# A two-layer graph network kernel: attribute split inside the placing loop, two transposes in one bank, batch norm by column, node stores in halves

## The chip, the cores and the metric

One core of a Trainium2 chip runs the whole program in one launch. The metric is the device time of that launch in microseconds (us), the median over several runs.

## The reference

50,000 nodes with 256 features, 25,000 edges sorted by destination, 20 attributes per edge. Cut to what is computed:

```python
# layer 0
filt = silu(edge_attr @ Wf1 + bf1) @ Wf2 + bf2
msg = x[dst] * filt
agg = segment_sum(msg, src, num_segments=N)
h = silu(agg @ Wu1 + bu1) @ Wu2 + bu2
mean, var = h.mean(0), h.var(0)
x = layernorm(x + x + gamma * (h - mean) * rsqrt(var + eps) + beta)
# layer 1
e = relu((x[dst] - x[src]) @ theta_w.T + theta_b + x[src] @ phi_w.T + phi_b)
out = where(isfinite(m), m, 0) with m = segment_max(e, dst, N)
x = layernorm(x + out)
```

## The kernel before

Each engine has its own hand-written program, and semaphores tie them together. Edges come in 49 tiles of 512 (four groups of 128), nodes in 97 full tiles of 128 partitions by four rows of 1 KB each, and a tail of 84 partitions. The loops are written with `pipeline(engine, count, unroll, stages)` (line 53): one step of it runs every stage for the tile that is the stage's lag behind the step. The first lag + unroll steps and the last ones are straight code; what is between is a hardware loop with `unroll` steps in a turn, in which an address or a semaphore's value that depends on the tile comes from a register.

The stages of the program, with their stretches in the span:

- **Set-up** (0 to 12 us): POOL clears tables, among them the zero-padded attributes `attr_s` (L440) and the payload table `pay` (L443); SP loads. DVE turns the sort keys into digits (L1043, L1044).
- **Counting** (12 to 87 us): a counting sort of the edges by their source. For each tile DVE writes one-hot rows of a digit (L1074) and PE adds them up (L583). Beside it ACT and POOL split all attributes of the launch into three bf16 parts: ACT casts (L873, 560 columns at a time, seven pieces for each of three parts), POOL subtracts what the cast kept (L470, 14 subtracts). The parts lie in `attr_p`, 120 columns per group (the trace calls it layer_all).
- **Placing** (88 to 482 us): for each tile PE transposes the digit rows into `high_bank` (`high_rows`, L615) and the attributes into `attr_bank` (`attr_rows`, L623), computes the edge filter (`filter_in` L641, `filter_out` L654), adds the tile to the table of counts (`update_table`, L583) and reads each edge's place out of it (`look_up`, L675 to L678). ACT copies the transposes out of PSUM (`high_copy` L886, `attr_copy` L890), casts the high part of the table (`table_high` L913), applies the silu (L903) and lays out the payload (L918). DVE forms the low part of the table (`read_table`, L1143), finds places and adds the bias to the filter (`filter_rows`, L1166, which counts the semaphore `filt`). POOL scatters filter and payload to the sorted table (L483, four indirect DMAs per tile). `attr_bank` is the first half of bank 4, which is also `filt_bank[1]`, so `attr_rows` waits for `filt` of the tile before, and the second half of `filter_out` waits for `attr_t` of a later tile.
- **Layer 0** (496 to 946 us): per tile SP loads sorted edges, POOL gathers node rows (L491), PE runs the update (L734, L745), ACT squares, DVE adds up values and squares in `acc_d` and `acc_q` and counts `stats`.
- **Batch norm** (946 to 966 us): PE sums `acc_d` and `acc_q` over the partitions with a matrix of ones (L767), so that mean, variance, scale and shift stand in all 128 partitions; DVE works on 128x256 tiles (L1278 to L1298).
- **Nodes** (952 to 1488 us): per node tile SP loads x (`load_nodes`, L407), POOL gathers the node's summed row with four indirect DMAs (`gather_nodes`, L532), PE adds x, the shift and the scaled row in PSUM (L780, L784), DVE and ACT do the layer norm. SP stores the result twice (`store_nodes`, L414): to `x1_tab`, from which layer 1 gathers, and to `out`, each one DMA of 512 KB. Six slots of buffers are used in turn; a slot is free when `nd_out` has counted its two stores. The first time that a slot is used, POOL clears it (L527), as the gather skips nodes without a row.
- **Layer 1** (1496 to 2261 us): per edge tile SP loads edges (L395, L396), POOL gathers from `x1_tab` (L491) and scatters the last rows of segments into `out` (L504). Before its first gather POOL waits for all node stores.

## Time and profile before

| | |
|---|---|
| time, median of 3 runs | 2263.7 us (2263.64 to 2263.76) |
| the profiled execution | 2262.5 us |
| its span | 2260.8 us |
| busy: PE, DVE, POOL, ACT | 1819.1, 1571.4, 1405.7, 1053.8 us |
| granted TensorE clock, mean | 0.942 |
| DMA | 353.14 MB, mean 156 GB/s |
| node stores to `x1_tab`, to `out`, from issue to landing | 3.6 us, 4.8 us |

The span is the time between the first and the last recorded instruction. Busy shares are means over stages that have different limits, so each stage is read by itself. The trace names tiles by the buffer they lie in: `attr_s` is node_x_all, `attr_p` and `node_d` are layer_all, the one-hot rows are msg_hot, `x1_tab` is x_tab.

### The profile page before, as it was taken

To read this page: it belongs to the slowest core of one execution; us is meant where nothing else is said; L and a number is where in the kernel's file an instruction comes from. 1 tells how busy PE (TensorE), PEld (TensorE's weight loads), DVE (VectorE), ACT (ScalarE), POOL (GpSimd) and SP (SyncE) were. 2 spreads that over 40 slices of the span, in tenths; PEclk is the share of its full clock that TensorE was granted. 3 is DMA by queue.
4 is the path that set the end of the run, shared out by engine and by line. 5 is a ranking of instruction groups with operands and counts; after the bars stand their busy time and mean duration, and the time that the engine had idled before them with its cause. 6 is when DMAs were issued, how large, how long until landed. Compare 5 with 4: busy or idle time off the path is not lost.

```text
span 2260.8 us, 34057 instructions
## 1 busy us (share of the span) xinstructions
PE 1819.1 (80%) x8258; PEld 1140.6 (50%) x8275; DVE 1571.4 (70%) x4955; ACT 1053.8 (47%) x2235; POOL 1405.7 (62%) x1422
## 2 busy tenths in 40 slices
PE   4899999968999999777787778747777777776774
PEld 3688888855666666533333333324444444444442
DVE  9977777757999998778888888835544444444443
ACT  4133333323434343357777777744444444444443
POOL 7044444455544444277777777747777777777775
PEclk7999999988999999989999999978899889999897
DMA  3011111135666566269999999943333333333332
GB/s 85 13 71 66 66 61 71 64 109 167 189 177 191 171 185 216 80 220 327 346 338 342 337 341 342 344 145 81 79 87 93 93 94 97 98 98 97 101 98 67
DMA packets 242254, 353.14 MB, mean 156 GB/s; under 512 B 109491, under 2 KB 167599, under 8 KB 242086
## 3 DMA queue, kind: packets, MB, share of 16 engines
q1 hardware_dynamic: 149686, 183.15, 25.7%
q0 software_dynamic: 65856, 141.45, 19.8%
q10 hardware_dynamic: 26672, 28.09, 3.7%
q8 instruction: 15, 0.25, 0.0%
q14 instruction: 25, 0.20, 0.0%
HBM read 210.72 MB, written 180.47 MB: 173 GB/s over the span
## 4 chain that ended last, share of the span: by engine, by line
POOL 26%; PE 19%; issue 18%; DVE 18%; DMA 12%; ACT 5%; POOLq 1%; DVEq 1%; SPq 0%; ACTq 0%
POOL gathered_all L491 8%; POOL out_dram L504 6%; POOL node_x_all L491 6%; POOL layer_all L532 5%; PE bank L654 5%; DMA layer_all<-d_sorted,node_i 5%; DMA gathered_all<-in_x_dram,ends_i 3%; DVE layer_all L1253 3%; PE bank L821 2%; PE bank L823 2%; DMA out_dram<-node_x_all 2%; PE bank L583 2%; PE bank L745 1%; PE bank L734 1%; DVE stats L1340 1%
## 5 line engine op out<-in xcount | busy, mean ns | idle before, releaser
L532 POOL DMA_INDIRECT layer_all<-d_sorted,node_i x392 | 391.5, 999 | 123.9 <-issue 106.6
L483 POOL DMA_INDIRECT sorted<-pay_t,place_i x196 | 192.9, 984 | 250.1 <-issue 191.9
L491 POOL DMA_INDIRECT gathered_all<-in_x_dram,ends_i x196 | 206.1, 1051 | 219.0 <-DVE ends_i L1189 167.0
L784 PE MATMUL bank<-layer_all,ident 128*128 128x512 f32 x392 | 198.3, 629 | 103.2 <-DVE layer_all L1329 103.2
L981 ACT ACTIVATE node_x_all<-bank,neg,inv 128x256 f32<-128x256 f32 x392 | 224.6, 573 | 56.6 <-DVE neg L1360 56.1
L491 POOL DMA_INDIRECT gathered_all<-x_tab,ends_i x196 | 188.5, 962 | 83.7 <-issue 54.8
L504 POOL DMA_INDIRECT out_dram<-layer_all,tail_i x196 | 195.6, 998 | 66.3 <-issue 58.2
L983 ACT ACTIVATE layer_all<-bank,neg,inv 128x256 f32<-128x256 f32 x392 | 225.8, 576 | 0.0
L491 POOL DMA_INDIRECT node_x_all<-x_tab,ends_i x196 | 185.2, 945 | 59.7 <-issue 58.5
L821 PE MATMUL bank<-h_xt,w_dst 128*128 128x512 f32 x392 | 215.4, 633 | 0.3 <-ACT h_xt L1014 0.3
L780 PE MATMUL bank<-node_x_all,ident 128*128 128x512 f32 x392 | 202.2, 598 | 13.2 <-DVE shift_b L1298 12.2
L823 PE MATMUL bank<-h_xt,w_src 128*128 128x512 f32 x392 | 205.0, 605 | 0.0
L1329 DVE SCALAR_TENSOR_TENSOR layer_all<-layer_all,node_i,bank 128x256 f32<-128x256 f32 x392 | 162.1, 476 | 47.4 <-DMA layer_all<-d_sorted,node_i 46.8
L654 PE MATMUL bank<-wf_s,h_xt 128*128 128x256 f32 x784 | 181.3, 385 | 7.2 <-issue 7.1
L745 PE MATMUL bank<-wu_s,layer_all 128*128 128x256 f32 x784 | 183.0, 387 | 2.1 <-ACT layer_all L948 1.6
L784 PEld LDWEIGHTS bank<-layer_all,ident 128*128 128x128 f32 x392 | 67.9, 192 | 230.4 <-DVE layer_all L1329 179.5
L948 ACT ACTIVATE layer_all<-bank,cols 128x512 f32<-128x512 f32 x98 | 67.4, 687 | 242.3 <-PE bank L734 242.3
L734 PE MATMUL bank<-layer_all,wu_s 128*128 128x512 f32 x392 | 180.3, 603 | 0.0
L1414 DVE TENSOR_TENSOR_SCAN layer_all<-same_row,layer_all,bank 128x512 f32<-128x512 f32 x96 | 122.7, 1280 | 82.1 <-PE bank L823 80.4
L1197 DVE TENSOR_TENSOR goes_on<-edge,next_key 128x4 bf16<-128x4 f32 x98 | 15.4, 157 | 230.5 <-DMA out_dram<-layer_all,tail_i 230.5
L802 PE MATMUL bank<-ident,gathered_all 128*128 128x128 f32 x392 | 59.5, 301 | 129.6 <-DMA node_x_all<-x_tab,ends_i 129.5
L745 PEld LDWEIGHTS bank<-wu_s,layer_all 128*128 128x128 f32 x784 | 146.3, 191 | 30.8 <-ACT layer_all L948 5.5
(188 smaller groups left out, 3791.6 us busy)
## 6 DMA issues: line engine op xcount, KB each, us to landing
node_x_all<-in_x_dram SPq DMA_DIRECT2D x97, 512.0 KB
x_tab<-layer_all SPq DMA_DIRECT2D x97, 512.0 KB, 3.6
out_dram<-node_x_all SPq DMA_DIRECT2D x97, 512.0 KB, 4.8
edge<-sorted SPq DMA_DIRECT2D x49, 520.0 KB, 4.2
d_sorted<-layer_all ACTq DMA_DIRECT2D x49, 512.0 KB, 3.3
layer_all<-d_sorted,node_i POOLq DMA_INDIRECT x392
sorted<-pay_t,place_i POOLq DMA_INDIRECT x196, 2.4
gathered_all<-in_x_dram,ends_i POOLq DMA_INDIRECT x196
```

What stands on the lines that cost most here:

```text
L491: pool.indirect_dma_start(out=to[:, g, :], out_offset=None, in_=table, in_offset=bass.IndirectOffsetOnAxis(ap=idx[g], axis=0)).then_inc(do ...
L504: pool.indirect_dma_start(out=out, out_offset=bass.IndirectOffsetOnAxis(ap=tail_i[:, t.slot(4), g:g + 1].bitcast(U32), axis=0), in_=sq[:, ...
L532: pool.indirect_dma_start(out=node_d[0:rows, s, j, :], out_offset=None, in_=d_sorted, in_offset=bass.IndirectOffsetOnAxis(ap=node_i[0:rows ...
L654: mm = pe.matmul(filt_bank[j][:, (g % 2) * D:(g % 2 + 1) * D], h1[:, t.slot(2), c, g * P:(g + 1) * P], wf2_s[:, c, :], start=(c == 0), sto ...
L734: mm = pe.matmul(bank[o][:, :], wu1_s[:, c, o * P:(o + 1) * P], agg[:, s, c, :], start=(c == 0), stop=(c == KC - 1))
L745: mm = pe.matmul(bank[2 + j][:, (g % 2) * D:(g % 2 + 1) * D], zt[:, s, c, g * P:(g + 1) * P], wu2_s[:, c, :], start=(c == 0), stop=(c == K ...
L780: pe.matmul(z[i], ident2[0:rows, 0:rows], node_x[0:rows, s, 2 * i:2 * i + 2, :].rearrange("p a d -> p (a d)"), start=False, stop=False)
L784: pe.matmul(z[i], ident[0:rows, 0:rows], node_d[0:rows, s, 2 * i:2 * i + 2, :].rearrange("p a d -> p (a d)"), start=False, stop=True).then ...
L821: pe.matmul(bank[5 + o][:, :], w_dst[:, c, o * P:(o + 1) * P], xt2[:, s, c, :], start=(c == 0), stop=False)
L823: mm = pe.matmul(bank[5 + o][:, :], w_src[:, c, o * P:(o + 1) * P], xt[:, s, c, :], start=False, stop=(c == KC - 1))
L981: act.activation(node_x[0:rows, s, j, :], z(j, rows), ACT.Identity, scale=inv[0:rows, s, 1, j:j + 1], bias=neg[0:rows, s, 1, j:j + 1])
L983: mm = act.activation(node_d[0:rows, s, j, :], z(j, rows), ACT.Identity, scale=inv[0:rows, s, 0, j:j + 1], bias=neg[0:rows, s, 0, j:j + 1])
```

## The change

1. **Set-up.** POOL clears only the last 88 of the 196 columns of `attr_s` and only the constant columns of `pay`, and a small new buffer `attr_c` of four slots.
2. **Attribute split per tile.** The split before placing is gone. In the placing loop ACT casts a tile's attributes three times into `attr_c` (128x4x60, 4x40, 4x20) and POOL subtracts twice (128x80). PE's transposes read `attr_c` at fixed addresses. `attr_bank` is now the second half of bank 1, whose first half is `high_bank`; the waits of `attr_rows` on `filt` and of `filter_out` on `attr_t` are gone, `high_rows` waits for `attr_t`, and ACT's `high_copy` waits for `attr_bank`.
3. **Order and unrolling.** On ACT the order of a step is silu, table's high part, digit rows, attributes, payload, casts. PE, ACT and POOL unroll four steps in place of two; DVE still two. The copies of the layer 1 weights (`weights_out`) move into ACT's pipeline.
4. **Batch norm by column.** DVE adds the squares over the groups, PE sums each feature into one PSUM column, DVE works on 128 partitions by 2 to 4 columns, and PE spreads scale and shift out again. `stats` counts twice per tile, so that `acc_d` is summed while `acc_q` is still being added.
5. **Node gathers** without the six clearings.
6. **Node stores in halves**: each 512 KB store becomes two of 256 KB (128 partitions by 2 KB), the first of them issued when half of the tile is normalized. The stores to `out` of the last six tiles count a semaphore of their own, for which POOL waits only after its first four gathers of layer 1, and SP issues layer 1's first eight edge loads ahead of the last two tiles' stores.

```diff
         def store_nodes(t, rows=P, r=R):
             s = t.slot(SLOTS)
-            sp.wait_ge(nd["rows"], 2 * (t.n + 1))
-            for table, norm in ((x1_tab, node_d), (out, node_x)):
-                to = node_tiles(table)[t.n] if rows == P else table[NN * P * R:N, :].rearrange("(p r) d -> p r d", r=R)
-                sp.dma_start(to, norm[0:rows, s, 0:r, :]).then_inc(nd_out[s], 16)
-        pipeline(sp, NN + 1, SLOTS, [(SLOTS - 1, node_stage(store_nodes)), (0, node_stage(load_nodes))])
-        sp.wait_ge(s_placed1, 1)
-        pipeline(sp, NT, 4, [(0, load_edges(1, l1))])
+            for i in range(2):
+                sp.wait_ge(nd["rows"], 2 * t.n + i + 1)
+                for table, norm in ((x1_tab, node_d), (out, node_x)):
+                    to = node_tiles(table)[t.n] if rows == P else table[NN * P * R:N, :].rearrange("(p r) d -> p r d", r=R)
+                    at_end = table is out and t.k is None and t.n > NN - SLOTS
+                    sp.dma_start(to[:, 2 * i:2 * i + 2, :], norm[0:rows, s, 2 * i:2 * i + 2, :]).then_inc(
+                        s_out_end if at_end else nd_out[s], 16)
+        def first_edges(t):
+            if t.k is None and t.n == NN - 2:
+                sp.wait_ge(s_placed1, 1)
+                for c in range(4):
+                    load_edges(1, l1)(Tile(c))
+        pipeline(sp, NN + 1, SLOTS, [(SLOTS - 1, node_stage(store_nodes)), (0, node_stage(load_nodes)),
+                                     (SLOTS - 1, first_edges)])
+        pipeline(sp, NT, 4, [(0, lambda t: None if t.k is None and t.n < 4 else load_edges(1, l1)(t))])
...
+        pool.memset(attr_s[:, REST:COLS, :], 0.0).then_inc(s_const, 1)
...
-        pool.memset(pay[:, :, :, :], 0.0).then_inc(s_const, 1)
+        pool.memset(pay[:, 0, :, 1], 0.0)
+        pool.memset(pay[:, :, :, W1 - 1], 0.0).then_inc(s_const, 1)
...
+        pool.memset(attr_c[:, :, :, G * len(PAIRS):P], 0.0).then_inc(s_const, 1)
...
-        for j in range(2):
-            for q in range(SPLITS):
-                pool.wait_ge(sort_s[0]["attr_cast"], j * SPLITS + q + 1)
+        pool.wait_ge(s_attr_in, 48)
+        def attr_rest(j):
+            def body(t):
+                so = sort_s[0]
+                at = attr_s[:, bass.ds(t.n * SUB, SUB), :]
+                pool.wait_ge(so["attr_cast"], 2 * t.n + j + 1)
                 pool.nop(nofuse=True)
-                pool.tensor_tensor(attr_s[:, q * CH:(q + 1) * CH, :], attr_s[:, q * CH:(q + 1) * CH, :],
-                                   attr_p[:, q * CH:(q + 1) * CH, (0, 3)[j], :],
-                                   ALU.subtract).then_inc(sort_s[0]["attr_left"], 1)
+                pool.tensor_tensor(at, at, attr_c[:, t.slot(4), :, (0, 3)[j] * G:((0, 3)[j] + 1) * G],
+                                   ALU.subtract).then_inc(so["attr_left"], 1)
+            return body
...
-        pipeline(pool, NT, 2, [(0, scatter_payload(0, sort_s[0], sorted0))])
+        pipeline(pool, NT, 4, [(1, attr_rest(1)), (0, attr_rest(0)), (5, scatter_payload(0, sort_s[0], sorted0))])
...
         def gather_nodes(t, rows=P, r=R):
             s = t.slot(SLOTS)
-            wait(pool, nd_out[s], 32 * t.turn(SLOTS))
+            wait(pool, nd_out[s], 64 * t.turn(SLOTS))
             pool.nop(nofuse=True)
-            if t.k is None and t.c < SLOTS:
-                pool.memset(node_d[:, s, :, :], 0.0).then_inc(nd["cleared"], 1)
-                pool.wait_ge(nd["cleared"], t.c + 1)
             pool.wait_ge(nd["index"], t.n + 1)
...
+            if t.k is None and t.c == 0:
+                pool.wait_ge(s_out_end, 32 * SLOTS)
+                pool.nop(nofuse=True)
...
-            pool.wait_ge(nd_out[s], 32 * ((NN + 1 + SLOTS - 1 - s) // SLOTS))
+            pool.wait_ge(nd_out[s], 64 * ((NN + 1 + SLOTS - 1 - s) // SLOTS) - 32)
...
-    attr_bank = bank[4][:, 0:TE // 2].bitcast(BF16)
+    attr_bank = bank[1][:, TE // 2:TE].bitcast(BF16)
...
                 wait(pe, so["high_ready"], t.n)
+                if a == 0:
+                    wait(pe, so["attr_t"], t.n)
                 for g in range(SUB):
                     mm = pe.transpose(high_bank[:, g * P:(g + 1) * P],
                                       row_digit_b[:, bass.ds(t.n * SUB + g, 1)].to_broadcast([P, P]), ident_b[:, :])
                 mm.then_inc(so["high_bank"], 1)
             def attr_rows(t):
-                wait(pe, so["attr_t"], t.n)
-                wait(pe, so["filt"], 2 * (t.n - 1))
+                pe.wait_ge(so["attr_c"], t.n + 1)
                 for g in range(SUB):
-                    mm = pe.transpose(attr_bank[0:G * len(PAIRS), g * P:(g + 1) * P],
-                                      attr_p[:, bass.ds(t.n * SUB + g, 1), :, :].rearrange("p a k g -> p (a k g)"),
-                                      ident_b[:, :])
+                    mm = pe.transpose(attr_bank[:, g * P:(g + 1) * P], attr_c[:, t.slot(4), g, :], ident_b[:, :])
...
                 for j in range(2):
                     wait(pe, so["filt"], 2 * (t.n - 1) + j + 1)
-                    if j == 1:
-                        wait(pe, so["attr_t"], t.n + 2, NT)
...
-                pipeline(pe, NT, 2, [(2, filter_out), (1, filter_in), (2, update_table), (2, look_up), (0, high_rows),
+                pe.wait_ge(s_const, 13)
+                pipeline(pe, NT, 4, [(2, filter_out), (1, filter_in), (2, update_table), (2, look_up), (0, high_rows),
                                      (0, attr_rows), (1, base_in), (1, last_rows_in)])
...
-        pe.wait_ge(L["stats"], NT)
+        def column_sum(to, rows, first, last):
+            for c in range(KC):
+                for g in range(first, last):
+                    mm = pe.matmul(to[:, c:c + 1], rows(g)[:, c * P:(c + 1) * P], ones[:, 0:1],
+                                   start=(g == first), stop=(g == last - 1))
+            return mm
         pe.wait_ge(s_order, 3)
-        for j, acc in enumerate((acc_d, acc_q)):
-            for g in range(SUB):
-                mm = pe.matmul(bank[7][:, j * D:(j + 1) * D], ones[:, 0:P], acc[:, g, :],
-                               start=(g == 0), stop=(g == SUB - 1))
+        pe.wait_ge(L["stats"], 2 * NT - 1)
+        column_sum(bank[7][:, 0:KC], lambda g: acc_d[:, g, :], 0, SUB)
+        pe.wait_ge(s_bn, BN_SQUARES)
+        column_sum(bank[7][:, KC:2 * KC], lambda g: bn_sum[:, :], 0, 1).then_inc(s_sum, 1)
+        pe.wait_ge(s_bn, BN_SCALE)
+        for c in range(KC):
+            mm = pe.matmul(scale_row[:, c * P:(c + 1) * P], bn_col[:, 4, c:c + 1].to_broadcast([P, P]), ident[:, :],
+                           start=True, stop=True)
         mm.then_inc(s_sum, 1)
...
+            def attr_cast(j):
+                first, last = ((0, 3), (3, 5), (5, 6))[j]
+                def body(t):
+                    if j == 0:
+                        wait(act, so["attr_bank"], t.n - 3)
+                    else:
+                        act.wait_ge(so["attr_left"], 2 * t.n + j)
+                    to = attr_c[:, t.slot(4), :, first * G:last * G].rearrange("p s (k g) -> p s k g", g=G)
+                    at = attr_s[:, bass.ds(t.n * SUB, SUB), :].rearrange("p s (k g) -> p s k g", k=1)
+                    act.nop(nofuse=True)
+                    act.copy(to, at.to_broadcast([P, SUB, last - first, G])).then_inc(
+                        so["attr_c" if j == 2 else "attr_cast"], 1)
+                return body
...
             if a == 0:
-                pipeline(act, NT, 2, [(2, table_high), (2, lay_out), (1, silu_h1), (0, high_copy), (0, attr_copy),
-                                      (1, last_rows_out)])
+                pipeline(act, NT, 4, [(3, weights_out), (4, silu_h1), (4, table_high), (3, high_copy), (3, attr_copy),
+                                      (5, lay_out), (4, last_rows_out), (2, attr_cast(2)), (1, attr_cast(1)), (0, attr_cast(0))])
...
+        bn(dve.tensor_reduce(bn_sum[:, :], acc_q.rearrange("p g d -> p d g"), mybir.AxisListType.X, ALU.add))
...
+        mean, sd_of, scale, left = bn_col[:, 0, :], bn_col[:, 3, :], bn_col[:, 4, :], bn_col[:, 5, :]
+        bn(dve.tensor_scalar(bn_col[:, 0:2, :].rearrange("p j c -> p (j c)"), bank[7][:, 0:2 * KC], 1.0 / N, None,
+                             ALU.mult))
+        bn(dve.tensor_tensor(bn_col[:, 2, :], mean, mean, ALU.mult))
...
         dve.wait_ge(s_bn_sd, 1)
...
+        bn(dve.reciprocal(left, sd_of))
+        bn(dve.tensor_tensor(scale, left, cols[:, 5, :], ALU.mult))
...
+        bn(dve.tensor_tensor(left, mean, scale, ALU.mult))
+        bn(dve.tensor_tensor(left, cols[:, 6, :], left, ALU.subtract))
         for j in range(3):
-            bn(dve.tensor_copy(shift_parts[:, j, :], bn_shift[:, :]))
+            bn(dve.tensor_copy(shift_parts[:, :, j], left))
             if j < 2:
-                bn(dve.tensor_tensor(bn_shift[:, :], bn_shift[:, :], shift_parts[:, j, :], ALU.subtract))
...
+        dve.wait_ge(s_sum, 3)
+        bn(dve.tensor_copy(shift_b[:, :, :], bank[7][0:3, D:2 * D].rearrange("p (a d) -> p a d", a=1).to_broadcast(
+            [3, 2, D])))
```

PE in the placing loop, one step's transposes before the filter. L615 is the digit rows, L623 the attributes, L654 the filter's second matmul; "ISA" is an instruction that sets a register. Before:

```order
L615 MATMUL bank<-ident_b,row_digit_b 128x128
L623 ISA
L623 MATMUL bank<-ident_b,layer_all 120x128
L623 ISA
L623 MATMUL bank<-ident_b,layer_all 120x128
L623 ISA
L623 MATMUL bank<-ident_b,layer_all 120x128
L623 ISA
L623 MATMUL bank<-ident_b,layer_all 120x128
L647 REGISTER_ALU
L654 MATMUL bank<-wf_s,h_xt 128x256 x4
```

The same place in the changed kernel, where L629 is the digit rows, L636 the attributes and L666 the filter:

```order
L629 MATMUL bank<-ident_b,row_digit_b 128x128
L634 REGISTER_ALU
L636 MATMUL bank<-ident_b,attr_c 128x128 x4
L661 REGISTER_ALU
L666 MATMUL bank<-wf_s,h_xt 128x256 x8
```

The four attribute transposes follow one another without an instruction between them, and the filter's groups of four are no longer parted by a wait.

ACT in the placing loop, one step before (the silu is L903):

```order
L886 COPY row_line<-bank 128x512
L890 COPY attr_t<-bank 120x512
L913 CAST tab_hi<-bank 128x392
L918 ISA
L918 COPY pay_t<-pay 128x4x4
L902 ISA
L903 ACTIVATE h_xt<-bank,cols 128x512
```

One step after (the silu is L940, the high part L950, the casts L931):

```order
L940 ACTIVATE h_xt<-bank,cols 128x512
L950 CAST tab_hi<-bank 128x392
L901 COPY row_line<-bank 128x512
L905 COPY attr_t<-bank 128x512
L957 ISA
L957 COPY pay_t<-pay 128x4x4
L927 REGISTER_ALU
L931 COPY attr_c<-node_x_all 128x4x20
L927 ISA
L931 COPY attr_c<-node_x_all 128x4x40
L931 ISA
L931 COPY attr_c<-node_x_all 128x4x60
```

The high part of the table is now cast ahead of the digit rows, and three casts have been added at the end of the step.

SP near the end of the node stage, after the change: stores of tile 95, edge loads of layer 1, the last two tiles' stores (the piece with four pairs of loads is shown by one pair).

```order
L413 DMA x_tab<-layer_all 128x512
L413 DMA out_dram<-node_x_all 128x512
L392 DMA edge<-sorted 128x4x4
L393 DMA next_key<-sorted 128x4x1
```

Before, these loads stood behind the last store.

## Rows read from the trace of the kernel before

**Rows 1.** Windows: stretch, length, busy of PE, PEld, DVE, ACT, POOL, clock, DMA share, GB/s.

```profile
160.00:400.00 240.00, 230.61 (x1784) 202.46 (x1783) 180.28 (x688) 87.83 (x177) 115.81 (x118) 1.00 0.18 65
1000.00:1460.00 460.00, 365.79 (x868) 145.45 (x882) 389.98 (x1669) 348.18 (x792) 351.41 (x353) 0.99 0.97 339
1228.00:1232.00 4.00, 3.06 (x9) 1.04 (x7) 2.80 (x15) 1.97 (x6) 3.08 (x4) 1.00 1.01 394
```

**Rows 2.** Timeline of set-up: start, length, engine, line, operation, [idle before it <-releaser].

```profile
4.72 4.49 DVE L1043 TENSOR_SCALAR part_i<-key_i 128x196 int32<-128x196 int32 x1 [1.07 <-DMA key_i<-in_src_dram]
7.70 1.39 POOL L443 MEMSET pay<- 128x1568 f32 x1
9.13 0.44 DVE L1044 TENSOR_SCALAR part_i<-key_i 128x196 int32<-128x196 int32 x1
```

**Rows 3.** Timeline of counting, DVE, POOL and ACT.

```profile
28.10 0.69 DVE L1074 TENSOR_TENSOR msg_hot<-iota_b,twice 128x1024 bf16<-128x1024 bf16 x1 [0.18 <-PE bank L583]
28.18 23.23 POOL L470 TENSOR_TENSOR node_x_all<-node_x_all,layer_all 128x560 f32<-128x560 f32 x14
41.52 0.66 ACT L873 CAST layer_all<-node_x_all 128x560 bf16<-128x560 f32 x1 [0.51 <-POOL node_x_all L470]
58.26 0.69 DVE L1074 TENSOR_TENSOR msg_hot<-iota_b,twice 128x1024 bf16<-128x1024 bf16 x1
69.80 0.71 DVE L1074 TENSOR_TENSOR msg_hot<-iota_b,twice 128x1024 bf16<-128x1024 bf16 x1
```

**Rows 4.** Timeline of placing on PE, at 433 to 451 us and at its end.

```profile
433.44 0.67 PE L623 MATMUL bank<-ident_b,layer_all 128*120 128x128 bf16 x4 [0.33 <-DVE pay_t L1166]
434.44 3.71 PE L654 MATMUL bank<-wf_s,h_xt 128*128 128x256 f32 x16 [0.34 <-issue]
442.12 3.69 PE L654 MATMUL bank<-wf_s,h_xt 128*128 128x256 f32 x16
450.68 3.72 PE L654 MATMUL bank<-wf_s,h_xt 128*128 128x256 f32 x16 [0.34 <-issue]
466.52 3.69 PE L654 MATMUL bank<-wf_s,h_xt 128*128 128x256 f32 x16
473.92 3.67 PE L654 MATMUL bank<-wf_s,h_xt 128*128 128x256 f32 x16
```

**Rows 5.** One group by line, 160 to 400 us: count, busy, mean ns, idle before.

```profile
L1143 DVE TENSOR_TENSOR tab_lo<-bank,tab_hi 128x392 bf16<-128x392 f32 x29 | 16.4, 567 | 57.1 <-ACT tab_hi L913 57.1
```

**Rows 6.** Timeline of POOL's node gathers: the first, two more at the start, the last.

```profile
951.80 1.02 POOL L532 DMA_INDIRECT layer_all<-d_sorted,node_i  x1 [0.88 <-POOL layer_all L527]
955.76 1.00 POOL L532 DMA_INDIRECT layer_all<-d_sorted,node_i  x1 [0.30 <-issue]
958.59 1.00 POOL L532 DMA_INDIRECT layer_all<-d_sorted,node_i  x1 [0.86 <-POOL layer_all L527]
1470.19 0.99 POOL L532 DMA_INDIRECT layer_all<-d_sorted,node_i  x1 [0.31 <-issue]
```

**Rows 7.** DMA queues, first of 600 to 900 us, then of 1000 to 1460 us: packets, MB, share.

```profile
q10 hardware_dynamic: 17944, 17.82, 17.2%
...
q1 hardware_dynamic: 37854, 137.85, 84.0%
```

**Rows 8.** Timeline around the batch norm, DVE and PE.

```profile
956.36 1.75 DVE L1284 RECIPROCAL bn_tmp<-bn_tmp 128x256 f32<-128x256 f32 x1 [0.48 <-ACT bn_tmp L968]
965.62 1.91 PE L780 MATMUL bank<-node_x_all,ident 128*128 128x512 f32 x2 [12.21 <-DVE shift_b L1298]
972.93 0.20 DVE L1354 RECIPROCAL inv<-sd 128x8 f32<-128x8 f32 x1 [0.20 <-ACT sd L974]
```

**Rows 9.** Timeline between nodes and layer 1 (SP, POOL), and the page's DMA issues.

```profile
1488.36 0.34 SPq L414 DMA_DIRECT2D x_tab<-layer_all  x1
1495.52 0.96 POOL L491 DMA_INDIRECT gathered_all<-x_tab,ends_i  x1 [24.33 <-DVE ends_i L1189]
...
x_tab<-layer_all SPq DMA_DIRECT2D x97, 512.0 KB, 3.6
```

More of the change, by code:

```diff
@@ L404, in load_nodes @@
                 s = t.slot(SLOTS)
-                wait(sp, nd_out[s], t.turn(SLOTS) * 32)
+                wait(sp, nd_out[s], t.turn(SLOTS) * 64)
                 from_x = node_tiles(x)[t.n] if rows == P else x[NN * P * R:N, :].rearrange("(p r) d -> p r d", r=R)
@@ L637, in filter_in @@
                 def filter_in(t):
+                    if t.k is None and t.c == 0:
+                        pe.wait_ge(s_wt_used, 4)
+                        pe.wait_ge(s_filt_w, 16 * len(PAIRS))
                     pe.wait_ge(so["attr_t"], t.n + 1)
@@ L778, in node_rows @@
                     wait(pe, nd["rows"], 2 * (t.n - 3) + i + 1)
-                    pe.matmul(z[i], ones_b[:, 0:rows], shift_b[:, :, :].rearrange("p a d -> p (a d)"), start=True, stop=False)
+                    pe.matmul(z[i], ones_b[0:3, 0:rows], shift_b[:, :, :].rearrange("p a d -> p (a d)"), start=True,
+                              stop=False)
                     pe.matmul(z[i], ident2[0:rows, 0:rows], node_x[0:rows, s, 2 * i:2 * i + 2, :].rearrange("p a d -> p (a d)"),
@@ L889, in attr_copy, with weights_out @@
                     act.wait_ge(so["attr_bank"], t.n + 1)
-                    act.copy(attr_t[0:G * len(PAIRS), :], attr_bank[0:G * len(PAIRS), :]).then_inc(so["attr_t"], 1)
+                    act.copy(attr_t[:, :], attr_bank).then_inc(so["attr_t"], 1)
+                def weights_out(t):
+                    if t.k is None and t.c == 0:
+                        act.wait_ge(s_wt, 1)
+                        for j, w in enumerate((w_dst, w_src)):
+                            for c in range(KC):
+                                act.copy(w[:, c, :], bank[3 + 2 * j + c][:, 0:D]).then_inc(s_wt_used, 1)
                 def last_rows_out(t):
@@ L916, in lay_out @@
                     s = t.slot(2)
+                    if a == 0 and t.k is None and t.c == 0:
+                        act.wait_ge(s_pay, 1)
                     wait(act, so["scattered"][s], 64 * t.turn(2))
@@ L951, in squares @@
                 s = t.slot(2)
-                wait(act, L["stats"], t.n - 1)
+                wait(act, L["stats"], 2 * (t.n - 1))
                 for g in range(SUB):
```

105 lines of the change are left out of this document (43 added, 62 removed).

## The prediction

> **What bounds the kernel now.** I read the windows first. From 160 to 400 us, in placing, PE is busy for 230.61 of 240 us while DVE (180.28), POOL (115.81) and ACT (87.83) have room, and the DMA share is 0.18 [rows 1]: PE is the bound there. From 1000 to 1460 us, in the nodes, no engine is full but the DMA share is 0.97 at 339 GB/s, and POOL issues 353 gathers [rows 1]; the timeline then decides which of the two bounds. The first gather starts at 951.80 and the last at 1470.19, 518.39 us apart [rows 6]. The two starts at 955.76 and 958.59 lie 2.83 apart with one clearing between them; two gathers without a clearing lie 1.30 apart (353 in 460 us), so a clearing costs 1.53. With 391 gaps of 1.30 (508.3) and five clearings (7.65) only 2.4 us are left, so POOL is never stopped and issues a tile every 5.2 us. The groups by line give the room of the others in placing, the timelines of set-up, counting, batch norm and the seam to layer 1 the rest. Layer 0 and layer 1 hold no changed work beyond a semaphore and the first loads.
>
> **The change, part by part.** I reckon against the profiled execution, 2262.5 us, 1.2 below the median of the runs.
>
> Set-up. DVE's digit operation L1043 takes 4.49 where its twin L1044 takes 0.44; it ends at 9.21, just when POOL's last clearing ends (7.70 + 1.39 = 9.09) [rows 2]. The change clears 3,140 columns less (2,160 of `attr_s`, 980 of `pay`); 1.39 us for 1,568 is 0.89 ns each, so 2.8 us. I take 2.2, as new small clearings have fixed parts; ends 0 and 2.8.
>
> Counting. The hot rows of tile after tile start 1.154 us apart once the split is over: ten periods from 58.26 to 69.80. The twelve periods from 28.10 to 58.26 took 30.16 where 12 × 1.154 is 13.85; 16.3 us are lost, beside 23.23 us of POOL's subtracts [rows 3]. That is 0.7 us lost for each us of subtracting. The split leaves this stage but for what the placing pipeline does ahead of its first step: some five subtracts of 80 columns, at 23.23/14/560 = 2.96 ns a column 0.24 each, 1.2 us in all, costing 0.8, and a small clearing. I take 14.5; ends 10 and 16.3.
>
> Placing. A turn of PE's loop holds two steps: 434.44 to 450.68 is 16.24, 8.12 per step. Straight code at the end of the stage does a step in 7.40 (466.52 to 473.92) [rows 4]. The wait of `attr_rows` on DVE's `filt` is 0.33, once a turn; the rest is a register instruction ahead of each attribute transpose and the loop's own turn, 0.34 and more put down to issue. Within the turn the steps take 7.68 (to 442.12) and 8.56 [rows 4]; the second holds the turn and the wait and is 0.88 longer, so without the wait a turn costs 0.55. Now 44 steps lie in the loop (22 turns); with four steps to a turn it is 40 (10 turns). If a step without turn or wait takes 7.40, the gain is 44 × 0.72 − 10 × 0.55 = 26.2; I take 26. Ends: only the waits and the twelve turns go, 22 × 0.33 + 12 × 0.55 = 13.9; or the turns come to cost nothing, 31.7.
>
> What covers the work that is moved in: DVE waits 57.1 us for ACT ahead of 29 L1143, 1.97 per tile [rows 5], of a step of 8.12, so its own work is some 6.2; two subtracts of 0.24 beside it make 6.7, under 7.40. POOL is idle for 240 − 115.81 = 124 us in 29.5 tiles [rows 1], 4.2 per tile, against 0.5. ACT is busy for 87.83 us [rows 1], 3.0 per tile; three casts, each below the 0.66 of a cast of 560 columns [rows 3], make at most 5.0. So each holds at 7.40, with DVE the nearest, 0.7 away. The transposes in one bank now wait for ACT's copies of the tile before; ACT has 2.4 us a step to spare, and the filter's 3.7 us on PE lie between them. ACT's new order puts the table's high part, for which DVE waits, ahead of the digit rows; that shortens DVE's wait.
>
> Here the subtracts' cost to DVE is weighed. In counting the row shows 0.7 us lost per us of subtracting [rows 3]; in placing 98 subtracts at 0.24, 23.5 us, would cost 16.5 if DVE were the bound. The Trainium skill (SBUF — State Buffer, Who interferes with whom) states that GpSimd and VectorE share a port pair that one instruction holds to its end; by that alone a DVE without slack would lose all 23.5 us, and the row of counting bears a good part of it out. As DVE idles here, I take nothing, and rival B is the other case.
>
> Node gathers. Six clearings go. Five lie between gathers, 5 × 1.53 = 7.65, and about 1 stands ahead of the first gather (0.88 idle, released by the clearing itself [rows 6]). POOL issues without a stop, so the last gather comes 8.6 earlier; ends 4 and 9.5.
>
> Batch norm. POOL's gathers run on during it, so its length is hidden by six slots of work: the first product of the nodes starts at 965.62, after 12.21 us idle on the shift [rows 8]. But the seventh tile's gather needs the first slot stored, and POOL comes to it some 8.6 us earlier. A wide reciprocal takes 1.75, a narrow one 0.20 [rows 8]; with some ten such steps narrowed, the batch norm ends about 8 earlier, in step with POOL. By itself 0; if it did not shorten, the gain on the gathers would go: that is their low end.
>
> Half stores. Bytes stay at 339 GB/s; packets go from 4 KB to 2 KB. In the nodes a packet of the hardware queue took 0.840 × 460 × 16 / 37,854 = 163 ns; in layer 0 the 1 KB packets of queue 10 took 0.172 × 300 × 16 / 17,944 = 46 ns [rows 7]. Two packets of 2 KB thus lie between 163 and 184 ns. A line through both points gives 170. Stores are two thirds of the queue's 84.0%, 0.56 of the share, so the share grows by 0.02 (0.07 at most), from 0.97 to 0.99 (1.04). A window of 4 us ran at 394 GB/s with a share of 1.01 [rows 1], so a share near one is no hard wall. I take 0; at the far end, 1.04 × 5.21 = 5.42 per tile, 20 lost over 98 tiles.
>
> The seam. The last store of `x1_tab` is issued at 1488.36, the first gather of layer 1 starts at 1495.52, 7.16 later; a store to `x1_tab` lands in 3.6 [rows 9], and POOL now waits for these alone: 3.6, and by my estimate 0.9 to start, as ahead of the first node gather [rows 6]. That is 2.7 less, and half stores are smaller; but eight edge loads now stand ahead of the last two tiles' stores on SP, at 0.34 each up to 2.7, in part hidden as SP waits there for the rows. I take 2; ends 0 and 3.5.
>
> Sum: 2.2 + 14.5 + 26 + 8.6 + 2 = 53.3. 2262.5 − 53.3 = 2209.2 profiled, and 1.2 more, 2210, for the median. All low ends make 28 (2236), all high ends 64 (2200).
>
> **The rivals.**
>
> B. Placing gets a new bound. DVE's 6.7 per tile and ACT's chain of three casts with two subtracts between them come close to 7.40; every step waits a little more. Against it stand the idle times above, for it that the subtracts cost DVE 0.7 per us in counting. The step stays near 8.0, 49 × 0.12 is a gain of about 5 in place of 26: 2231. Chance 0.16.
>
> D. Counting stays slow in part, since the first casts and subtracts and POOL's casts into `pay` still lie there: gain 5 in place of 14.5, 2219. For it: the losses of 0.7 per us; against: only 1.2 us of subtracts are left. Chance 0.05.
>
> C. Slower: twice as many stores make the DMA the bound of the nodes. Place: the six slots come free late, and POOL's gathers wait on `nd_out`. It decides, against all other gains, from 53.3 / 98 = 0.54 us per tile, 5.75 in place of 5.21, that is below 307 GB/s; at 0.6 per tile the gathers' gain goes too: 2262.5 − 44.7 + 58.8 = 2276.6, 2278 as median. For it: the share of 0.97; against: the packets' bound of 20 us, and the window at 394 GB/s. The Trainium skill (DMA: Bandwidth & Descriptors, Rules for kernel authors) asks for at least 1 MiB per DMA for the best rate, which speaks against halving; this trace runs at 339 GB/s with pieces of 512 KB. Chance 0.03; a milder form (up to 20 lost, 2230) is inside the range.
>
> E. The change does nothing: PE's loop time is held by something that neither the wait nor the registers explain, and the rest is given back later, as layer 1 starts earlier but then waits for edge loads. Time 2262. For it: 0.34 of each turn is only put down to issue; against: counting's and the clearings' gains rest on no such reading. Chance 0.03.
>
> **How the numbers follow.** The forecast has 0.73, B 0.16, D 0.05, C 0.03, E 0.03. About 0.2% (4.5 us) is what a measurement of this kernel can tell from no change. Forecast, B and D are faster by more: 0.94; E is the same: 0.03; C is slower: 0.03. The range goes from all high ends to all low ends and a little beyond, 2199 to 2237, which takes in B, D and the milder DMA loss; C, E and combined losses stay out, under 2 in 10.
>
> **What would show it.** Placing: starts of L666 7.4 apart in the loop, no wait of L636 on DVE or ACT, DVE still idle ahead of L1182. Counting: hot rows 1.15 apart from the start. Nodes: gathers 1.30 apart from the first to the last, about 509 us, and a DMA share near 0.99; gaps ahead of L541 released by a store would be rival C. Seam: 4 to 5 us from the last `x1_tab` store to the first gather. The prediction is wrong if placing's step stays at 8 (B), if the nodes take more than 5.3 per tile (C), or if the total leaves 2199 to 2237.

## The result, and the profile after

The changed kernel takes 2194.88 us (median of 4 runs, 2194.01 to 2195.68) where the kernel before takes 2263.67 (2263.62 to 2263.76): a ratio of 0.969, interval 0.9678 to 0.9703. That is 68.8 us less; 53.3 were forecast, and the range ended at 2199. The profiled execution took 2195.68 with a span of 2193.9, so the traces differ by 66.9 us. These landmarks, as starts in the two traces, tell where:

| from | to | before | after | gained | forecast |
|---|---|---|---|---|---|
| start | the first transposes after counting (L701, now L711) | 87.92 | 70.92 | 17.0 | 16.7 |
| those | PE's first filter (L654, now L666) | 93.91 | 76.97 | 0 | 0 |
| first filter | last filter | 386.83 long | 348.00 long | 38.8 | 26 |
| last filter | first gather of layer 0 | 20.35 long | 19.82 long | 0.5 | 0 |
| that gather | first node gather | 450.71 long | 448.90 long | 1.8 | 1 |
| first node gather | last node gather | 518.39 long | 509.49 long | 8.9 | 7.6 |
| that | first gather of layer 1 | 25.33 long | 23.17 long | 2.2 | 2 |
| that | end of the span | 765.24 long | 767.58 long | −2.3 | 0 |

Placing holds 12.8 of the 13.6 us that the forecast lacked on the span. The windows of the changed kernel (columns as in [rows 1]), in placing and in the nodes:

```profile
160.00:400.00 240.00, 238.27 (x1950) 215.46 (x1983) 207.02 (x761) 115.14 (x297) 156.29 (x199) 1.00 0.20 73
940.00:1390.00 450.00, 410.35 (x861) 128.14 (x862) 382.71 (x1638) 339.63 (x773) 344.45 (x346) 0.98 0.98 341
```

In placing PE does 1950 matmul records in 240 us where it did 1784. The step is 7.26 us, so 240 us hold 33.1 steps and PE is busy for 238.27 / 33.1 = 7.21 per step; before it was 230.61 / 29.6 = 7.80 of 8.12 [rows 1, 4]. Matmuls of the same number and kind looked 0.6 us longer: the 0.96 of PE's time that seemed busy before was no sign that PE set the pace. The timeline of PE after the change shows a step from transposes to transposes:

```profile
207.16 0.38 PE L629 MATMUL bank<-ident_b,row_digit_b 128*128 128x128 bf16 x4
207.38 0.39 PE L636 MATMUL bank<-ident_b,attr_c 128*128 128x128 bf16 x4
207.61 3.67 PE L666 MATMUL bank<-wf_s,h_xt 128*128 128x256 f32 x16
211.33 0.38 PE L655 MATMUL bank<-attr_t,wf_s 128*128 128x512 bf16 x1
214.42 0.38 PE L629 MATMUL bank<-ident_b,row_digit_b 128*128 128x128 bf16 x4
```

The trace lists no idle time of PE at any place of the step, and every step is alike: L666 starts at 200.35, 207.61 and 214.87, whether a turn of the loop lies between or not. DVE beside it, with its one wait per tile:

```profile
210.94 1.28 DVE L1205 TENSOR_TENSOR pay_t<-bank,rows_b 128x512 f32<-128x512 f32 x2
213.21 0.57 DVE L1182 TENSOR_TENSOR tab_lo<-bank,tab_hi 128x392 bf16<-128x392 f32 x1 [0.98 <-ACT tab_hi L950]
```

The filter rows end at 212.22, 2.2 us ahead of PE's next transposes.

In counting the hot rows are 1.15 apart from 34.32 on, when POOL is through with the first tiles' subtracts (five of 80 columns, until 32.85), and DVE's digit operation is 2.04 us shorter than in [rows 2] and ends 2.1 earlier:

```profile
4.68 2.45 DVE L1082 TENSOR_SCALAR part_i<-key_i 128x196 int32<-128x196 int32 x1 [1.03 <-DMA key_i<-in_src_dram]
6.18 0.83 POOL L450 MEMSET pay<- 128x392 f32 x1
7.05 0.44 DVE L1083 TENSOR_SCALAR part_i<-key_i 128x196 int32<-128x196 int32 x1
35.48 0.69 DVE L1113 TENSOR_TENSOR msg_hot<-iota_b,twice 128x1024 bf16<-128x1024 bf16 x1
36.64 0.69 DVE L1113 TENSOR_TENSOR msg_hot<-iota_b,twice 128x1024 bf16<-128x1024 bf16 x1
```

In the nodes POOL's gathers answer to [rows 6], the first product to [rows 8], the first gather of layer 1 to [rows 9]:

```profile
893.69 1.01 POOL L541 DMA_INDIRECT layer_all<-d_sorted,node_i  x1 [32.44 <-DVE node_i L1304]
1403.18 0.99 POOL L541 DMA_INDIRECT layer_all<-d_sorted,node_i  x1 [0.31 <-issue]
1426.35 0.97 POOL L503 DMA_INDIRECT gathered_all<-x_tab,ends_i  x1 [22.18 <-DMA x_tab<-layer_all]
...
900.81 2.08 PE L805 MATMUL bank<-node_x_all,ident 128*128 128x512 f32 x2
```

391 gaps in 509.49 us are 1.303 each: POOL issues without a stop from the first to the last. The first product comes 7.1 us after the first gather; before it was 13.8 [rows 6, 8].

### The profile page after: what moved, and what is told of

Same layout as the page of the kernel before. It is cut to its first block, busy times and chain, and to the rows that moved or that the text cites. A ratio compares the mean times of both kernels' runs of the same rounds, so it can differ in the third digit from the quotient of the medians.

```text
span 2193.9 us, 34851 instructions
## 1 busy us (share of the span) xinstructions
PE 1846.7 (84%) x8237; PEld 1106.5 (50%) x8285; DVE 1555.7 (71%) x4951; ACT 1056.5 (48%) x2361; POOL 1413.1 (64%) x1502
## 4 chain that ended last, share of the span: by engine, by line
POOL 26%; PE 24%; issue 18%; DVE 14%; DMA 12%; ACT 3%; POOLq 1%; SPq 1%; DVEq 1%; ACTq 0%
POOL gathered_all L503 9%; PE bank L666 8%; POOL node_x_all L503 6%; POOL out_dram L516 6%; POOL layer_all L541 5%; DMA gathered_all<-in_x_dram,ends_i 4%; DMA layer_all<-d_sorted,node_i 4%; DVE layer_all L1294 3%; PE bank L846 2%; DMA out_dram<-node_x_all 2%; PE bank L848 2%; PE bank L690 2%; PE bank L595 2%; DVE layer_all L1372 2%; DVE stats L1383 2%
## 5 line engine op out<-in xcount | busy, mean ns | idle before, releaser
L805 PE MATMUL bank<-node_x_all,ident 128*128 128x512 f32 x392 | 223.0, 651 | 0.0
L666 PE MATMUL bank<-wf_s,h_xt 128*128 128x256 f32 x784 | 179.9, 383 | 0.0
L666 PEld LDWEIGHTS bank<-wf_s,h_xt 128*128 128x128 f32 x784 | 145.3, 190 | 17.6
```

Source lines behind the costliest of these rows:

```text
L666: mm = pe.matmul(filt_bank[j][:, (g % 2) * D:(g % 2 + 1) * D], h1[:, t.slot(2), c, g * P:(g + 1) * P], wf2_s[:, c, :], start=(c == 0), sto ...
L805: pe.matmul(z[i], ident2[0:rows, 0:rows], node_x[0:rows, s, 2 * i:2 * i + 2, :].rearrange("p a d -> p (a d)"), start=False, stop=False)
```

## The experiments

The profile before was read as PE-bound in placing. After the result another reading took its place, called **theory W** in the expectations: PE stood at the wait of the attribute transposes for DVE's filter rows, and what the forecast had priced as the loop's turn and the register instructions only showed because PE had no lead there.

**The bank undone.** `attr_bank = bank[4][:, 0:TE // 2]...`, with its waits:

```diff
-        attr_bank = bank[1][:, TE // 2:TE].bitcast(BF16)
+        attr_bank = bank[4][:, 0:TE // 2].bitcast(BF16)
...
                     pe.wait_ge(so["attr_c"], t.n + 1)
+                    if t.k is None and t.c == 0:
+                        pe.wait_ge(s_wt_used, 4)
+                    wait(pe, so["filt"], 2 * (t.n - 1))
...
+                        if j == 1:
+                            wait(pe, so["attr_t"], t.n + 2, NT)
```

> The changed kernel with the attribute transposes back in bank 4, which is also the filter's second bank, so that they wait for DVE's filter rows (filt) of the tile before and the filter's second half waits for attr_t of a later tile; all else as changed. Theory W (what held PE was that DVE's filt came late, so PE's sequencer stood at that wait and the register instructions and the loop's turn showed behind it; ACT's new order brings DVE some 2 us forward): filt is now there before the transposes even in the old bank, PE's step stays at 7.3, time within 5 us of 2194.9. Rival S (the shared bank itself is the cause): the wait comes back, the step is 7.7 to 8.1, 2217 to 2235 us. Rival R (the forecast's terms: each turn of the loop costs 0.55 whatever stands before it, and a wait 0.33 once a turn): ten waits, some 3 us, 2198.

Measured: 2194.77 us (2191.64 to 2197.06). The step stays at 7.26, as W has it, and rival S falls; the 3 us of R are too near the spread of the runs to be told. The shared bank itself costs nothing as long as DVE is early: in most steps the transposes start 2.3 to 2.4 us after the end of the filter rows for which they wait.

**ACT's order undone.**

```diff
-                    pipeline(act, NT, 4, [(3, weights_out), (4, silu_h1), (4, table_high), (3, high_copy), (3, attr_copy),
+                    pipeline(act, NT, 4, [(3, weights_out), (4, silu_h1), (3, high_copy), (3, attr_copy), (4, table_high),
```

> The changed kernel with ACT's old order: digit rows and attributes are copied out before the table's high part is cast; the bank stays the new one. W: DVE gets the high part later (idle ahead of L1182 up from 0.9 to about 2 us a tile), but PE waits for no filt ahead of the transposes, so the step stays at 7.3, within 5 us of 2194.9. Rival O (the order is what PE's step needs, through the table or the filter banks): a new wait of 0.3 or more a step, 2210 us or more. R: no change.

Measured: 2203.4 us (2201.52 to 2205.89), 8.5 slower. Most steps are 7.28 to 7.31 and 7.57 to 7.66 in turn, 7.44 in the mean of all 48 (357.33 us from the first filter to the last). Nine times between 160 and 400 us the filter, not the transposes, waits for DVE for more than 0.2 us, at most 0.37, because the filter's banks are emptied by the same late filter rows:

```profile
404.19 3.69 PE L666 MATMUL bank<-wf_s,h_xt 128*128 128x256 f32 x16 [0.23 <-DVE pay_t L1205]
411.47 3.67 PE L666 MATMUL bank<-wf_s,h_xt 128*128 128x256 f32 x16
419.02 3.69 PE L666 MATMUL bank<-wf_s,h_xt 128*128 128x256 f32 x16
```

So the order has a small worth of its own beside the new bank, a little less than rival O gave it, and W's "within 5" misses. DVE's idle time ahead of the table's low part is 1.14 us a tile, up from 0.90, not the 2 that W expected.

**Both undone.** The two edits above together.

> The changed kernel with the old bank and ACT's old order together; loops of four steps, fixed addresses of the transposes and the split per tile stay. W: PE waits for DVE's filt ahead of the attribute transposes in most steps again, step 7.6 to 8.0, 2212 to 2232 us, more than the two single runs together. S: the same as the old bank alone. R: some 3 us, 2198, since the loop's turns and the register instructions stay away.

Measured: 2247.97 us (2245.82 to 2252.62), 53.1 slower, though each alone costs 0 and 8.5. Rivals S and R fall. W gave the direction but too little: placing takes 401.56 us from the first filter to the last, longer than before the change. The timeline shows why:

```profile
412.39 0.38 PE L639 MATMUL bank<-ident_b,attr_c 128*128 128x128 bf16 x4 [1.00 <-DVE pay_t L1210]
420.75 0.38 PE L639 MATMUL bank<-ident_b,attr_c 128*128 128x128 bf16 x4 [0.53 <-DVE pay_t L1210]
...
414.35 0.57 DVE L1187 TENSOR_TENSOR tab_lo<-bank,tab_hi 128x392 bf16<-128x392 f32 x1 [2.11 <-ACT tab_hi L955]
419.33 1.27 DVE L1210 TENSOR_TENSOR pay_t<-bank,rows_b 128x512 f32<-128x512 f32 x2
```

This is a **ring**. PE's transposes end, ACT copies them and only then casts the table's high part, DVE waits for that (2.11 idle), works through its step to the filter rows, and PE waits for these ahead of the next transposes: 8.36 us around here, 8.37 in the mean of all steps. Read again, the kernel before shows the same ring:

```profile
434.14 0.58 ACT L890 COPY attr_t<-bank 120x512 bf16<-120x512 bf16 x1 [0.41 <-PE bank L623]
434.62 0.49 ACT L913 CAST tab_hi<-bank 128x392 bf16<-128x392 f32 x1
435.14 0.57 DVE L1143 TENSOR_TENSOR tab_lo<-bank,tab_hi 128x392 bf16<-128x392 f32 x1 [1.96 <-ACT tab_hi L913]
439.96 1.27 DVE L1166 TENSOR_TENSOR pay_t<-bank,rows_b 128x512 f32<-128x512 f32 x2
441.52 0.63 PE L623 MATMUL bank<-ident_b,layer_all 128*120 128x128 bf16 x4
```

From the transposes at 433.44 [rows 4] through ACT (434.14, 434.62), DVE (435.14 to 441.23) to the transposes at 441.52 it is 8.08 us, and 8.12 was the mean step. The last row shows no wait and yet closes the ring, 0.29 after DVE's end: the digit rows ahead of it ran from 441.30 to 441.69, so that PE was never idle. It holds in every step of the loop: the transposes start 0.25 to 0.32 us after the end of the filter rows for which they wait, though the trace lists a wait only in every second step.

**The bank alone, on the kernel before.** Loops of two, registers, ACT's old order and the early split stay.

```diff
-        attr_bank = bank[4][:, 0:TE // 2].bitcast(BF16)
+        attr_bank = bank[1][:, TE // 2:TE].bitcast(BF16)
...
+                    if a == 0:
+                        wait(pe, so["attr_t"], t.n)
...
-                    wait(pe, so["attr_t"], t.n)
-                    wait(pe, so["filt"], 2 * (t.n - 1))
...
-                        if j == 1:
-                            wait(pe, so["attr_t"], t.n + 2, NT)
...
                     act.wait_ge(so["high_bank"], t.n + 1)
+                    if a == 0:
+                        act.wait_ge(so["attr_bank"], t.n + 1)
```

> The kernel before with one part of the change: the attribute transposes in the second half of the digits' bank, with the waits that go with it; loops of two steps, a register instruction ahead of each transpose, ACT's old order, split ahead of placing. W: with no filt to wait for, PE's sequencer runs ahead and hides both the registers and the turns; the step falls from 8.12 to about 7.3 and the time by 35 to 40, to 2225 to 2229 us. R: only the waits go, 22 times 0.33, 2256. Rival U (loops of four are needed): 2240 to 2256.

Measured: 2233.52 us (2232.37 to 2235.52), 30.5 faster than the 2264.06 of the kernel before, run beside it. That is nearest to W, and 4.5 slower than its range. Most steps are 7.31 and 7.40 in turn; in two, of 9.45 and 8.01, the filter waits 1.98 and 0.53 for ACT's silu, and why is open. R and U fall.

**ACT's order alone, on the kernel before.**

```diff
-                    pipeline(act, NT, 2, [(2, table_high), (2, lay_out), (1, silu_h1), (0, high_copy), (0, attr_copy),
-                                          (1, last_rows_out)])
+                    pipeline(act, NT, 2, [(1, silu_h1), (1, table_high), (0, high_copy), (0, attr_copy),
+                                          (2, lay_out), (1, last_rows_out)])
```

> The kernel before with one part of the change: ACT casts the table's high part ahead of the digit rows and attributes; the old bank and its waits, loops of two steps and registers stay. W: DVE comes 1 to 2 us forward, filt is there before the transposes, step about 7.3 and 2225 to 2230 us, the same as the bank alone. S: no change, 2263. R: the waits go, 2256.

Measured: 2225.73 us (2224.08 to 2227.15), 38.3 faster: as W has it, and S and R fall. The order alone gives placing 37.7 of its 38.8 us (349.10 us from the first filter to the last), in the old bank, with loops of two and a register instruction ahead of every transpose. The window is that of [rows 1]:

```profile
160.00:400.00 240.00, 240.00 (x1988) 215.40 (x1986) 201.57 (x763) 92.93 (x198) 126.78 (x133) 1.00 0.20 73
...
421.60 0.38 PE L615 MATMUL bank<-ident_b,row_digit_b 128*128 128x128 bf16 x4
421.82 0.39 PE L623 MATMUL bank<-ident_b,layer_all 128*120 128x128 bf16 x4
422.05 3.67 PE L654 MATMUL bank<-wf_s,h_xt 128*128 128x256 f32 x16
428.87 0.38 PE L615 MATMUL bank<-ident_b,row_digit_b 128*128 128x128 bf16 x4
```

The transposes with registers take 0.39 where they took 0.67 [rows 4], and the step is 7.26 with PE busy for 240.00 of 240 us: once PE has lead, neither the registers nor the turn shows. The transposes now start 2.4 to 2.6 us after the end of the filter rows for which they wait.

**Loops of four alone, on the kernel before.** `pipeline(pe, NT, 4, [(2, filter_out), ...` in place of 2.

> The kernel before with PE's placing loop of four steps a turn in place of two, nothing else. W and R: the wait stays, and with it what shows behind it; 12 turns fewer at 0.55 to 0.88 each, 2253 to 2257 us. Rival U (the turn itself was what held PE): steps without a turn go to 7.4, 30 of 40 of them, 2240 or less.

Measured: 2262.02 us (median of 10 runs, 2259.98 to 2265.08), ratio 0.9991, interval 0.9982 to 1.0001: no difference that can be told. All three expectations miss. The transposes stay 8.03 to 8.16 apart in most steps, and the waits now show also in the steps that no longer have a turn:

```profile
400.19 0.67 PE L623 MATMUL bank<-ident_b,layer_all 128*120 128x128 bf16 x4 [0.37 <-DVE pay_t L1166]
408.24 0.67 PE L623 MATMUL bank<-ident_b,layer_all 128*120 128x128 bf16 x4 [0.20 <-DVE pay_t L1166]
416.40 0.64 PE L623 MATMUL bank<-ident_b,layer_all 128*120 128x128 bf16 x4 [0.31 <-issue]
```

So fewer turns bought nothing here: the ring's 8.1 us set the step and PE's costs lay inside it.

**POOL's subtracts in placing left out.**

```diff
-            pipeline(pool, NT, 4, [(1, attr_rest(1)), (0, attr_rest(0)), (5, scatter_payload(0, sort_s[0], sorted0))])
+            pipeline(pool, NT, 4, [(5, scatter_payload(0, sort_s[0], sorted0))])
...
-                            act.wait_ge(so["attr_left"], 2 * t.n + j)
+                            act.wait_ge(so["attr_cast"], 2 * t.n + j)
```

> The changed kernel without POOL's 98 subtracts in placing; ACT casts the whole attribute three times, so the low parts of the attributes are wrong. Forecast (the subtracts are hidden behind DVE's idle time): time within 2 us of 2194.9, and DVE's idle time ahead of L1182 grows from 0.9 us a tile by 0.2 to 0.7. Rival B (the subtracts hold DVE and through it PE): the step falls by 0.2 or more, 2185 us or less.

Measured: 2192.73 us (2192.24 to 2197.09). Placing is 348.00 long in both; DVE's idle ahead of L1182 is 37.0 / 33 = 1.12 in place of 0.90 a tile. The subtracts cost DVE 0.2 a tile (busy for 199.71 us of 240 in place of 207.02), and it had that to spare: rival B falls. The medians differ by 2.15, just outside the forecast's 2; 1.5 of that stands ahead of placing, where PE's first filter starts earlier (75.49).

**Subtracts put back into counting.**

```diff
+            for q in range(14):
+                part = node_x_all[:, (q % 7) * 560:(q % 7 + 1) * 560]
+                pool.tensor_tensor(layer_all[:, q * 560:(q + 1) * 560], part, part, ALU.subtract).then_inc(s_const, 1)
+            pool.wait_ge(s_const, 27)
```

> The changed kernel with 14 subtracts of 560 columns put back on POOL in counting, on an unused buffer, so that nothing but their place beside DVE's hot rows costs time; ACT's wide casts stay away. The forecast (0.7 us lost per us of subtracting): hot rows of 1.8 in place of 0.7 beside them, placing starts 14 to 16.3 later, 2209 to 2211 us. Rival (the casts of ACT and the chain between the two engines made the loss): under 5 later, 2200 or less.

Measured: 2207.49 us (2205.63 to 2208.78), 12.6 slower, a little less than the forecast; the first filter starts at 89.84, 12.9 later. The 14 subtracts took 20.97 us here (1.50 each, 1.66 before), so 0.61 us is lost per us, a little under the forecast's 0.7. POOL's subtracts do it without ACT's wide casts, and the rival falls. The hot row beside them:

```profile
31.72 1.60 DVE L1117 TENSOR_TENSOR msg_hot<-iota_b,twice 128x1024 bf16<-128x1024 bf16 x1
52.79 0.69 DVE L1117 TENSOR_TENSOR msg_hot<-iota_b,twice 128x1024 bf16<-128x1024 bf16 x1
```

**The clearings put back.**

```diff
+                if t.k is None and t.c < SLOTS:
+                    pool.memset(node_d[:, s, :, :], 0.0).then_inc(s_const, 1)
+                    pool.wait_ge(s_const, 14 + t.c)
```

> The changed kernel with POOL's six clearings of the node buffers put back. From the trace after the change the six are worth 10.7 us (1.8 ahead of the first gather, 8.9 between first and last): 2205.6. The forecast's term is 8.6: 2203.5. Rival (given back later, since the nodes are bound by the DMA): under 4, 2199 or less.

Measured: 2203.47 us (2201.12 to 2204.9), 8.6 slower, the forecast's figure; the 10.7 read from the traces is too much, and the rival falls. First to last gather is 517.0, 7.5 longer.

**A batch norm that ends later.**

```diff
+            for g in range(4):
+                dve.reciprocal(acc_q[:, g, :], acc_q[:, g, :])
+            dve.reciprocal(acc_d[:, 0, :], acc_d[:, 0, :])
             dve.wait_ge(s_bn_sd, 1)
```

> The changed kernel with five wide reciprocals (128x256, 1.75 us each, 8.75 in all) put into the batch norm on DVE, on buffers that are no longer read. From the trace, tile 0's last half store lands at 918.8 and POOL needs the slot at 924.9, 6.1 us later: 2.7 us lost, 2197.5. The forecast (batch norm off the path, but just in step with POOL): all or nearly all of 8.75 lost, 2203. Rival (the slots hide it all): 2195.

Measured: 2198.29 us (2197.91 to 2198.57), 3.4 slower; first to last gather is 2.65 longer. POOL stops twice, at the first gather of the seventh tile and the second of the eighth, 1.45 and 1.21 longer than its usual 0.30:

```profile
927.28 0.99 POOL L541 DMA_INDIRECT layer_all<-d_sorted,node_i  x1 [1.75 <-DVE node_i L1304]
935.01 1.00 POOL L541 DMA_INDIRECT layer_all<-d_sorted,node_i  x1 [1.51 <-issue]
```

The first stop is the wait for the slot, though the profile names DVE's index: that index was written by 910.87, while the first tile's last half store was issued at 922.66, and stores to `out` land 4.4 us (median) after their issue, which is 927.1. Counted from the first gather, that store went out 7.3 us later than in the changed kernel (28.10 in place of 20.77). So some 6 us of slack are there (7.3 less 1.45), not the none that the forecast assumed. The second stop comes in the middle of a tile and its cause is not shown, so that the close agreement with the 2.7 that was expected is in part luck.

**Whole stores.** One DMA of 512 KB to each table, as before, and `nd_out` counting 32 a tile.

```diff
-                        sp.dma_start(to[:, 2 * i:2 * i + 2, :], norm[0:rows, s, 2 * i:2 * i + 2, :]).then_inc(
+                        sp.dma_start(to, norm[0:rows, s, 0:r, :]).then_inc(
...
```

> The changed kernel with each node tile stored by one DMA of 512 KB to each table in place of two of 256 KB. The forecast: in the nodes 0 (POOL issues without a stop in either form), at the seam up to 1 us slower, 2195 to 2196. Rival C turned round (halves cost the DMA time): faster, 2175 to 2190. Second rival (halves free the slots in time; without them POOL waits): slower by 5 or more.

Measured: 2194.9 us (2193.67 to 2198.48): no difference, as forecast, and both rivals fall. The queue that stores and loads has a share of 83.9% with packets of 4 KB and of 84.0% with those of 2 KB, both over 940 to 1390 us:

```profile
q1 hardware_dynamic: 37021, 134.81, 83.9%
```

```profile
q1 hardware_dynamic: 61945, 135.33, 84.0%
```

The first is this run, the second the changed kernel (packets, MB, share). By this share two packets of 2 KB cost what one of 4 KB did.

**Edge loads behind the stores again.** `first_edges` left out, and the wait for `s_placed1` and all loads after the node stage.

> The changed kernel with layer 1's first edge loads behind all node stores again. From the trace: the eight loads took SP from 1413.12 to 1417.5 while the last two tiles' rows waited to be stored; without them the last stores go out earlier by up to 4 us, but layer 1's first indices come later, after the stores. Forecast (the early loads are worth what they cost, seam about 2): within 2 us of 2194.9. Rival 1 (they stand in the way): 2 to 4 faster. Rival 2 (layer 1's first gather waits for its indices): 2 to 5 slower.

Measured: 2195.96 us (2192.99 to 2197.85): within the runs' spread. Without the loads the last store to `x1_tab` is issued at 1419.36 in place of 1421.66, but POOL's first gather still comes 23.2 us after the last node gather (1402.1 to 1425.3; 1403.2 to 1426.35 with early loads): it then waits for its indices, where with early loads it waits for the store. The early loads are worth what they cost.

```profile
1425.30 0.96 POOL L503 DMA_INDIRECT gathered_all<-x_tab,ends_i  x1 [22.15 <-DVE ends_i L1228]
```

## Why the prediction was off, point by point

- **Set-up and counting**: 17.0 measured, 16.7 forecast; the digit operation gave 2.1, counting 14.9, so rival D falls. Putting subtracts back costs 12.6. The Trainium skill (SBUF — State Buffer, Who interferes with whom) says that VectorE and GpSimd share a port pair that one holds to its instruction's end. The trace agrees in counting: the hot row takes 1.60 beside a subtract of 1.50 and 0.69 without one. In placing a subtract of 80 columns takes 0.37 us in the mean, not the 0.24 of the forecast, and what it costs DVE, 0.2 us a tile, lies in DVE's idle time, as the forecast took it.
- **Placing**: this term failed, and with it the reading that "PE is the bound there". "If a step without turn or wait takes 7.40, the gain is 44 × 0.72 − 10 × 0.55 = 26.2" treated the wait, the registers and the turn as separate costs of PE, each with its price. The step was a ring of waits over PE, ACT and DVE of 8.1 us; the 7.40 of the straight code at the end was still held by it (the transposes at 465.77 waited 0.19 for DVE, and those at 473.67 started 0.14 after DVE's filter rows ended), and the turn's 0.55 had no price of its own. Either change, ACT's order (38.3) or the bank (30.5), opens the ring; loops of four do not. PE's own step is 7.26: 49 × 0.14 for the shorter step and 5.5 for the turns are some 12.4 of the 12.8 that the term lacked. The upper end of 31.7 rested on the same 7.40, and so the fast end of the range, 2199, stood too high. That ACT's order "shortens DVE's wait" stood in the forecast and was given no price; made alone it gives more than the bank alone. That the other terms lie close to what was measured does not bear out this reading of placing. Rivals B and E, which kept the step near 8, fall too.
- **Node gathers**: 8.6 by the run that puts the clearings back, 10.7 between the traces; 8.6 forecast. **Batch norm**: its length matters, but with 6 us of slack where the forecast saw it just in step: put 7.3 us later it cost 3.4, not the whole gain of the gathers.
- **Half stores**: 0, as taken; the low end of the packets' bound held. The Trainium skill (DMA: Bandwidth & Descriptors, Rules for kernel authors) asks for 1 MiB and more per DMA; between 512 and 256 KB this kernel shows no difference at 340 GB/s, where one load and four half stores are issued in a tile's 5.2 us and land 3.6 to 5.9 us (medians) after their issue. Rival C falls.
- **Seam**: 2.2 for 2, by the way that was forecast: from the issue of the last store to `x1_tab` to the first gather of layer 1 it is 4.7 us (1421.66 to 1426.35) where it was 7.16 [rows 9]. Layer 1 then took 2.3 longer to the end of the span. Its own work is the same in all kernels here but for its first loads and one wait, and over the fourteen profiles it took 765.1 to 767.6; with loops of four alone on the kernel before it was 767.6 too. So the 2.3 lies within what the runs differ by. Part of it may be TensorE's clock: in the changed kernel's profile a pair of the last tile's products took 1.92 us at 2161.87, with a granted clock of 0.50 from 2160 to 2163 (the lower of its two levels, 1.2 and 2.4 GHz), and 1.02 at 2164.69, with 0.97 from 2165 to 2175; PE had been idle for 2.90 us before 2156.09. Which share of the 2.3 this makes is not shown.

## What to carry to other kernels

Before a loop's step is called bound by its busiest engine, follow the waits once around: start at one instruction, go to what it releases on the next engine, and on until the same instruction of the next step; if that sum is the step, the step is a ring, and opening it at one place can give most of the gain while a second place adds little (here 37.7 or 31.5 us alone, 38.8 together). Small costs seen at the waiting place (registers, a loop's turn) are then not to be added up; here they vanished with the wait. A wait need not show as idle time: the test is how soon after its releaser the instruction starts. A change in another engine's order can open it, so it wants a price of its own.

## What was not expected of the hardware

With ACT's order changed and PE's program untouched, PE's busy time per step fell from 7.80 to 7.26 us, so a busy share of 0.96 stood beside 0.86 us of a step that could be saved. Four transposes with a register instruction ahead of each took 0.67 us behind a wait and 0.39 with none. Halving a store's packets from 4 KB to 2 KB left the DMA share of the queue at 84%.
